# A flag from the maxima of the weights' low bits, and casts moved from VectorE and GpSimd to ScalarE

### Which function is being tuned?

```python
n   = LN(x);  normed = n * rsqrt(max(sum(n*n), 1e-12))
sim = einsum('bnd,bmd->bnm', normed, normed)
counter = softplus(sum(relu(sim), -1) @ W1 + b1)
x = x + LN(concat([n, counter]) @ W2)
a = LN(x)
h = silu(a @ w1.T * s1) * (a @ w2.T * s2)      # 128 -> 512
h = gelu(h @ h1.T * t1)                        # 512 -> 512, exact gelu
h = gelu(h @ h2.T * t2)                        # 512 -> 512
x = x + LN(h @ w3.T * s3)                      # 512 -> 128
```

### What was edited?

The flag becomes the maximum over the lower 16 bits of every float32 weight, taken by VectorE straight from the loaded weights (`weights_rest`), and summed over partitions by one small matmul. The low parts `w_lo` are still made, later in the program, and only the copy of the feed-forward that uses them waits for them. ScalarE makes the high parts of the up weights and of h1, and the scaled parts of h1; GpSimd keeps those of h2 and w3. The up weights need no scaled part, as `a_hi` and `a_lo` now carry a factor of 4096. The high part of the gated product is cast on ScalarE and all its low halves are made on VectorE. `gate` writes to a buffer of its own with four turns instead of over the loaded weights. Twelve of 28 warm-up matmuls go, one table load of ScalarE fewer is written, and the order of the work on all engines changes.

```diff
+        gate_f = sb("gate_f", [P, 4, GW])
-        w_his = sb("w_his", [P, NS * 512], F16)
+        w_his = sb("w_his", [P, NS * 512 - 2 * HID], F16)
...
+            def weights_rest(i):
+                c, w = parts[i]
+                loaded = [s for c0, c1, s in blocks if c0 <= c < c1][0]
+                dve.wait_ge(loaded, 16)
+                s = step(nc.vector.tensor_reduce(lo_most[:, i:i + 1], wf[:].bitcast(U16)[:, 2 * c:2 * (c + w):2],
+                                                 AX.X, ALU.max))
+                if i == len(parts) - 1:
+                    dve.wait_ge(vec_step, s)
+                    nc.vector.tensor_reduce(lo_any[:], lo_most[:], AX.X, ALU.max).then_inc(lo_any_ready, 1)
...
+            def weights_high(i):          # ScalarE; weights_scaled likewise, into w_his
+                c, loaded = act_high[i]
+                act.wait_ge(loaded, 16)
+                nc.scalar.activation(w_hi[:, c:c + 1024], wf[:, c:c + 1024], ACT.Copy,
+                                     scale=W_SCALE).then_inc(w_hi_act, 1)
...
-                nc.gpsimd.tensor_scalar(ho_hi[:, g % BG, m], gate_tile(n), 1.0 / LO_SCALE, 0.0,
-                                        ALU.mult, ALU.add).then_inc(up_hi_ready, 1)
+                nc.scalar.activation(ho_hi[:, g % BG, m], gate_tile(n), ACT.Copy,
+                                     scale=1.0 / LO_SCALE).then_inc(up_hi_ready, 1)
...
             keep_busy(WARM_UP)
-            keep_busy(12)
...
             similarity(0, [4])
             similarity(0, [5])
+            counter(0)
+            n_transpose(2)
             n_transpose(3)
             similarity(0, [6])
             similarity(0, [7])
-            counter(0)
-            similarity(1, [0])
-            similarity(1, [1])
             attn_data(0)
             attn_data(1)
+            similarity(1, [0])
+            flag_total()
             counter(1)
...
-            attn_counter(1)
-            counter(2)
-            counter(3)
-            weights_gram()
-            a_transpose(0)
-            attn_data(2)
-            flag_total()
-            weights_made()
             with pe.If(flag_value() == 0):
                 ffn(False)
...
             # ScalarE
             relu_sums(1, [7])
-            z_size(2)
-            softplus_exp(2)
-            z_positive(2)
+            a_high(0)
             softplus_ln(2)
-            z_size(3)
-            softplus_exp(3)
-            a_high(0)
-            softplus_ln(3)
             nc.scalar.preload_act_table_set("silu_and_others")
             silu(0, [0])
...
             # VectorE, feed-forward of groups 0 and 1
+            softplus_low(2)
+            weights_low(1)
             softplus_sum(3)
+            weights_low(2)
...
+            weights_low(3)
...
+            weights_low(4)
...
+            weights_low(5)
```

More of the change, by code:

```diff
@@ L27 @@
 I32 = mybir.dt.int32
+U16 = mybir.dt.uint16
 P = 128
@@ L35 @@
 WARM_UP = 16
+A_SCALE = 4096.0
 GT = 4
@@ L216, in build, with scaled @@
         parts = [(c, min(1024, c1 - c)) for c0, c1, _ in blocks for c in range(c0, c1, 1024)]
[L218 to L227, removed]
+        act_high = [(c, loaded) for c0, c1, loaded in blocks[:2] for c in range(c0, c1, 1024)]
         pool_high = [(c, loaded) for c0, c1, loaded in blocks[2:] for c in range(c0, c1, 512)]
+        def scaled(c):
+            return c - 2 * HID
         def hid_index(layer, g, m):
@@ L260, in gate_tile @@
         def gate_tile(n):
[L262 removed]
+            return gate_f[:, n % 4]
         def row_bank(g):
@@ L507, in a_high @@
                 act.wait_ge(aT_ready, g + 1)
-                nc.scalar.copy(a_hi[:, g], row_bank(g)).then_inc(a_hi_ready, 1)
+                nc.scalar.activation(a_hi[:, g], row_bank(g), ACT.Copy, scale=A_SCALE).then_inc(a_hi_ready, 1)
             def silu(g, ms):
@@ L517, in silu, with up_hi @@
                                          scale=colk[:, m:m + 1]).then_inc(silu_done, 1)
+            def up_hi(g, m):
+                n = M * g + m
+                act.wait_ge(gate_done, n + 1)
+                if g >= BG:
+                    act.wait_ge(down_ready, g - BG + 1)
+                nc.scalar.activation(ho_hi[:, g % BG, m], gate_tile(n), ACT.Copy,
+                                     scale=1.0 / LO_SCALE).then_inc(up_hi_ready, 1)
             def gelu(layer, g, ms=range(M)):
@@ L538, in _ @@
             n_high(1)
+            weights_high(0)
             relu_sums(0, [0])
+            relu_sums(0, [1])
             root(2)
-            relu_sums(0, [1])
             root(3)
             relu_sums(0, [2])
+            attn_weights_high()
             relu_sums(0, [3])
-            attn_weights_high()
+            weights_scaled(1)
             relu_sums(0, [4])
             relu_sums(0, [5])
+            z_size(0)
             n_high(2)
             n_high(3)
-            relu_sums(0, [6])
@@ L551, in _ @@
-            relu_sums(0, [7])
-            z_size(0)
             nc.scalar.preload_act_table_set("natural_log_exp_and_others")
             softplus_exp(0)
+            relu_sums(0, [6])
             z_positive(0)
+            relu_sums(0, [7])
+            softplus_ln(0)
             relu_sums(1, [0])
-            softplus_ln(0)
+            z_size(1)
+            softplus_exp(1)
+            z_positive(1)
+            softplus_ln(1)
             relu_sums(1, [1])
-            z_size(1)
             relu_sums(1, [2])
-            softplus_exp(1)
+            weights_scaled(2)
@@ L575, in _ @@
-            a_high(0)
-            softplus_ln(3)
             nc.scalar.preload_act_table_set("silu_and_others")
             silu(0, [0])
-            z_positive(3)
[L580 to L585, removed]
+            z_positive(2)
+            silu(0, [1])
+            a_high(1)
+            silu(0, [2])
+            up_hi(0, 0)
+            up_hi(0, 1)
+            silu(0, [3])
+            z_size(3)
@@ L586, in _ @@
+            silu(1, [0])
+            up_hi(0, 2)
+            silu(1, [1])
+            up_hi(0, 3)
+            z_positive(3)
             silu(1, [2])
             silu(1, [3])
+            nc.scalar.preload_act_table_set("natural_log_exp_and_others")
+            softplus_exp(3)
+            softplus_ln(3)
             nc.scalar.preload_act_table_set("gelu_and_others")
@@ L590, in _ @@
             gelu(0, 0, [1])
+            up_hi(1, 0)
+            up_hi(1, 1)
+            up_hi(1, 2)
             gelu(0, 0, [2])
+            up_hi(1, 3)
             gelu(0, 0, [3])
@@ L608, in _ @@
             silu(2, [3])
-            nc.scalar.preload_act_table_set("gelu_and_others")
-            gelu(1, 1, [1])
-            nc.scalar.preload_act_table_set("silu_and_others")
+            up_hi(2, 0)
+            up_hi(2, 1)
+            up_hi(2, 2)
+            up_hi(2, 3)
             silu(3, [0])
@@ L621, in _ @@
             gelu(0, 2, [0])
+            up_hi(3, 0)
             gelu(0, 2, [1])
+            up_hi(3, 1)
             gelu(0, 2, [2])
+            up_hi(3, 2)
+            up_hi(3, 3)
             gelu(0, 2, [3])
@@ L681, in counter @@
                     pe.wait_ge(z_read, g - 1)
+                elif i:
+                    pe.wait_ge(flag_ready, 1)
                 pe.wait_ge(relu_done, (g + 1) * GT)
@@ L725, in a_transpose, with product @@
                 mm.then_inc(aT_ready, 1)
-            def product(dst, w_col, hi, lo, first, last, general):
+            def product(dst, w_col, w_for_lo, hi, lo, first, last, general):
                 w = slice(w_col, w_col + P)
@@ L732, in product, with low_parts @@
                     nc.tensor.matmul(dst, w_lo[:, w], hi, start=False, stop=False)
-                return nc.tensor.matmul(dst, w_his[:, w], lo, start=False, stop=last)
+                return nc.tensor.matmul(dst, w_for_lo, lo, start=False, stop=last)
+            def low_parts(general, off):
+                if general:
+                    pe.wait_ge(w_lo_ready, sum(c < off for c, _ in parts))
             def up(g, general, ms=range(M)):
+                low_parts(general, off_hid[0])
+                pe.wait_ge(w_hi_act, 1)
                 pe.wait_ge(a_hi_ready, g + 1)
@@ L742, in up @@
                         pe.wait_ge(gate_done, n - 1)
+                    else:
+                        pe.wait_ge(relu_done, B * NR)
                     for j in range(2):
-                        product(up_bank(m, j), off_up + j * HID + m * P, a_hi[:, g], a_lo[:, g],
+                        c = off_up + j * HID + m * P
+                        product(up_bank(m, j), c, w_hi[:, c:c + P], a_hi[:, g], a_lo[:, g],
                                 True, True, general).then_inc(up_ready, 1)
@@ L748, in hidden @@
                 src_hi, src_lo = ((ho_hi, ho_lo), (he_hi, he_lo))[layer]
+                low_parts(general, off_hid[layer] + M * HID)
+                if layer == 0:
+                    pe.wait_ge(w_hi_act, len(act_high))
+                    pe.wait_ge(w_his_act, len(act_high) - 1)
```

(109 more changed lines are left out.)

156 lines of the change are left out of this document (55 added, 101 removed).

### What did one profiled run look like?

One profiled execution on the slowest core, in us unless ns is written; L12 is line 12 of the kernel. 1 busy time (PEld: TensorE's weight loads), 2 busy tenths in 40 slices (PEclk: granted clock), 3 DMA queues, 4 the chain that ended last, 5 costly groups with the idle time before them and its releaser, 6 DMA issues.

```text
span 146.9 us, 2385 instructions
## 1 busy us (share of the span) xinstructions
PE 127.9 (87%) x778; PEld 66.6 (45%) x778; DVE 110.0 (75%) x347; ACT 97.1 (66%) x153; POOL 71.2 (48%) x96
## 2 busy tenths in 40 slices
PE   6979947999989769989999987999999999999700
PEld 2443414466529725335444443474644444455500
DVE  0967895964979849999999954786899854338681
ACT  3125771399986966349577668699997677773700
POOL 2000999991043234979501995039089980001930
PEclk9999995599999968999999999999999999999975
DMA  4799100000000000000000000000000010000033
GB/s 142 238 329 385 52 0 0 0 4 0 0 2 4 0 0 0 0 4 4 0 0 0 0 4 0 0 0 0 4 0 2 0 71 0 0 4 0 0 125 98
DMA packets 3757, 5.43 MB, mean 37 GB/s; under 512 B 416, under 2 KB 1824, under 8 KB 3744
## 3 DMA queue, kind: packets, MB, share of 16 engines
q1 hardware_dynamic: 3744, 5.25, 10.3%
HBM read 4.20 MB, written 1.05 MB: 36 GB/s over the span
## 4 chain that ended last, share of the span: by engine, by line
PE 33%; ACT 20%; DVE 20%; POOL 15%; issue 9%; DVEq 0%; POOLq 0%; ACTq 0%
POOL nrm L334 8%; PE ps_two L730 8%; PE ps_two L733 8%; PE ps_row L872 5%; ACT relu_sink L473 5%; DVE wf L1054 3%; POOL rstd L325 3%; DVE stats L938 3%; ACT silu_f L516 2%; PE ps_up L730 2%; PE ps_up L733 2%; PE ps_up L664 2%; ACT z_abs L487 2%; DVE ho_lo L1061 2%; POOL y L334 2%
## 5 line engine op out<-in xcount | busy, mean ns | idle before, releaser
L325 POOL TENSOR_TENSOR rstd<-base,neg_half 128x4 f32<-128x4 f32 x11 | 13.2, 1203 | 34.8 <-DVE base L947 34.8
L730 PE MATMUL ps_two<-ho_hi,w_hi 128*128 128x512 f16 x64 | 24.3, 379 | 1.1 <-DVE ho_lo L1061 0.7
L730 PE MATMUL ps_two<-he_hi,w_hi 128*128 128x512 f16 x64 | 24.3, 379 | 0.0
L733 PE MATMUL ps_two<-he_lo,w_his 128*128 128x512 f16 x64 | 24.3, 379 | 0.0
L733 PE MATMUL ps_two<-ho_lo,w_his 128*128 128x512 f16 x64 | 24.2, 379 | 0.0
L531 ACT ACTIVATE gelu_f<-ps_two,colk 128x512 f32<-128x512 f32 x32 | 21.8, 682 | 0.0
L473 ACT ACTIVATE relu_sink<-ps_up 128x1024 f32<-128x1024 f32 x16 | 16.4, 1026 | 5.7 <-PE ps_up L666 5.6
L380 POOL TENSOR_SCALAR ho_hi<-wf 128x512 f16<-128x512 f32 x16 | 11.4, 723 | 15.2 <-PE ps_two L782 11.8
L527 ACT ACTIVATE ho_hi<-ps_two,colk 128x512 f16<-128x512 f32 x16 | 11.0, 687 | 8.5 <-PE ps_two L733 8.4
L1054 DVE SCALAR_TENSOR_TENSOR wf<-ps_up,colk,silu_f 128x512 f32<-128x512 f32 x16 | 11.6, 744 | 6.6 <-PE ps_up L733 4.7
L516 ACT ACTIVATE silu_f<-ps_up,colk 128x512 f32<-128x512 f32 x16 | 10.7, 687 | 8.0 <-PE ps_up L733 7.9
(11 more groups left out here) (129 smaller groups left out, 275.9 us busy)
## 6 DMA issues: line engine op xcount, KB each, us to landing
wf<-h_w SPq DMA_DIRECT2D x2, 1024.0 KB, 9.6
x<-data SPq DMA_DIRECT2D x4, 256.0 KB, 3.7
wf<-up_w SPq DMA_DIRECT2D x1, 512.0 KB, 5.9
out<-x SPq DMA_DIRECT2D x2, 256.0 KB, 2.0
out<-x SPq DMA_DIRECT2D x4, 128.0 KB, 2.8
wf<-w_w SPq DMA_DIRECT2D x1, 256.0 KB, 10.8
aw<-attn_w SPq DMA_DIRECT2D x1, 128.0 KB, 4.4
ident<-identity SPq DMA_DIRECT2D x1, 64.0 KB, 3.4
```

Of the source, the lines that this page charges most:

```text
L325: nc.gpsimd.tensor_tensor(rstd[:, n - 1, g], base[:, n - 1, g], neg_half[:, 0:GT], ALU.pow).then_inc(rstd_ready[n], 1)
L730: nc.tensor.matmul(dst, w_hi[:, w], hi, start=first, stop=False)
L733: return nc.tensor.matmul(dst, w_his[:, w], lo, start=False, stop=last)
```

### How fast was the old version?

| what | before |
|---|---|
| median of 3 executions | 147.8 us (146.62 to 148.04) |
| the profiled execution: its own time, its span | 148.85 us, 146.9 us |
| TensorE busy | 127.9 us, 87% |
| VectorE busy | 110.0 us, 75% |
| ScalarE busy | 97.1 us, 66% |
| GpSimd busy | 71.2 us, 48% |
| chain that ended last, by engine | TensorE 33%, ScalarE 20%, VectorE 20%, GpSimd 15%, issue 9% |

### What was predicted before the run?

The prediction took a 10.2 us gap between attention and a feed-forward with TensorE nearly full as the time to win. It summed 147.8 - 8 + 2 + 1.5 = 143.3, said 143.0 us, between 138.0 and 147.5 us.

### Did it help?

The kernel now needs 3.6% less time.

| | before | after |
|---|---|---|
| median | 147.67 us (146.62 to 148.04, 4 runs) | 141.84 us (141.13 to 142.80, 4 runs) |
| ratio to before, 95% interval | | 0.964 (0.957 to 0.971) |
| the profiled execution: its own time, its span | 148.85 us, 146.9 us | 142.80 us, 141.0 us |
| TensorE / VectorE / ScalarE / GpSimd busy | 127.9 / 110.0 / 97.1 / 71.2 us | 122.3 / 110.6 / 107.6 / 46.8 us |

The change makes the kernel 5.8 us faster by the medians. All ratios here compare undisturbed executions alone (of 25 of the kernel before, the 12 from 145.51 to 147.55 us), so a ratio can differ a little from that of the medians, and the traced execution of the kernel before, 148.85 us, is not one of them.

The account below looks back on a forecast made before the run.

Parts of the forecast that it names:

- The time and the side: Whole kernel: 143.0 us; chances 0.74 for faster by over 1%, 0.14 for within 1%, 0.12 for slower by over 1%.
- The stretch between attention and feed-forward, -8 us: From the last similarity group's start to the first feed-forward product: 10.2 us shrinks to about 2 us, -8 us.
- the 2 us that were to remain: Left of the 10.2 us before the first feed-forward product, for the last sums, the transpose and two casts.
- the reason given first: In the 10.2 us gap, squaring, summing and reading back low halves as a flag; VectorE's bit maxima come much earlier.
- the second cause: In the same gap, ScalarE does softplus for groups 2 and 3 before casting a_hi(0); the change puts the cast first.
- The attention stage, +2 us for ScalarE's casts: Five casts of 1024 columns, about 5 us on nearly full ScalarE, part going into earlier idle time: +2 us.
- zero for warm-ups and rows together: The shorter warm-up and the rows normalised without a weight block between them count as zero together.
- The feed-forward, +1.5 us: VectorE gets low weights and four more low halves, about 11 us, mostly hidden: +1.5 us.
- The other side, VectorE's 11 us coming out whole at 150.5 us: VectorE already limits the first batch: +9 instead of +1.5 us, ending at 150.5 us; slower by over 1% had chance 0.12.

### Why was the prediction right, and which of its steps were not?

**The main cause.** The gain needs the new order of the work around the similarity: with three steps of it undone nothing is left, though the new flag and the moved casts stay. With three things put back into the changed kernel (the 12 warm-ups, softplus of groups 2 and 3 ahead of the cast of `a_hi(0)`, the high part of group 0 that the first product reads, on ScalarE, and the h2 and w3 weights prepared ahead of softplus of group 0) it took 147.63 us, against 147.67 us before and 141.84 us with the change. The largest part is the softplus order: with that alone put back it took 144.76 us, 2.9 us more. The early weights alone gave 143.14 us and the warm-ups alone 142.20 us, both too close to the change to be told from it; the three single steps add up to 4.6 us and together cost 5.8 us. This does not price the new flag and the moved casts at nothing. TensorE's own new order stayed in that kernel and made the early weights dearer (the last similarity ended at 46.05 us, against 43.90 us before, and the stretch behind it took 6.5 us, against 8.7 us). And a flag made from the low parts needs the weights early, so the new flag may be a condition of the new order.

**The time and the side** (143.0 us forecast, 141.84 us measured) came out, but that the total came so close is luck: one term of the sum was off by 3.4 us one way, another by 5.8 us the other way.

**The stretch between attention and feed-forward, -8 us.** It measured -4.6 us, 8.7 us to 4.1 us from the end of the last similarity. The forecast counted from the start of the last group of similarity matmuls; so counted it went from 10.2 us to 5.6 us, and not to the 2 us that were to remain, since VectorE still finishes group 1's residual and moments ahead of `a_lo(0)`. It was off by 3.4 us, and the reason given first for it fell as the main one: the flag was named first, but the kernel before with the test left out took 0.995 of its time (0.988 to 1.003). The chain shows why: ScalarE had softplus of groups 2 and 3 to do, and cast `a_hi(0)` only at 50.1 us; the flag added the last 1.25 us. The forecast did name that softplus as the second cause, and with its order put back 2.3 us of the 4.6 us went: the stretch took 6.5 us. By the traces the other half is about 1 us each of the flag's wait and of the attention of group 1, which TensorE now does ahead of the last similarity; the forecast had no term for the latter.

**The attention stage, +2 us for ScalarE's casts and zero for warm-ups and rows together.** It measured -3.8 us: the wrong sign, and with 5.8 us the largest miss of the sum. The casts cost what was forecast (five at 1.05 us), and ScalarE is full in that stage (15.65 of 16 us between 17 and 33 us). But in the kernel before TensorE had been waiting 2.9 us for group 3's rows and then ran at the half clock (0.79 granted between 17 and 33 us, 1.00 after), and the similarity had started 1.2 us later. About 1 us of the 3.8 us may be a longer stretch at the half clock in the one traced execution of before: without the test, with the same order, that stretch was 3.4 us long instead of 6.8 us and the last similarity ended 1.1 us earlier. The rows are not worth anything by themselves, though: the kernel before with these rows normalised first took 1.006 of its time, since TensorE then waited the same 2.9 us for softplus of group 0, which stood behind GpSimd's weights.

**The feed-forward, +1.5 us.** It measured +2.2 us in the first batch and +0.3 us after it. The mechanism holds: the low weights now lie in the stretch where VectorE is full, and TensorE's work hides most of them. With the h2 and w3 weights moved early again the first batch took 52.7 us instead of 56.2 us, but in a trace without the 3.4 us at the half clock with which the batch starts in the changed kernel; with the weights late, the gated products cast on GpSimd and no half clock there it took 55.3 us.

**Terms that the sum lacked.** ScalarE also got the 16 casts of the gated products (9.4 us in total), and VectorE the maxima (6.5 us). The first are worth little: with them on GpSimd the changed kernel took 142.26 us. The second were not tested alone.

**The other side, VectorE's 11 us coming out whole at 150.5 us,** did not happen in the change. A kernel close to it was as slow, 151.82 us: the kernel before with group 3's rows first, with the test left out and with the low weights moved into the feed-forward, but with its other orders and its casts on GpSimd. Its trace shows another way to that time than VectorE's total, though: two blocks of low weights took 1.9 us each, against 1.24 us in the changed kernel, and stood ahead of the low half of softplus of group 3, for which TensorE waited 3.5 us and after which it ran 3.4 us at the half clock.

What stays open: whether the new order would pay with the old flag. That wasn't run. In the trace of before the old flag needs all low parts and the matmuls behind the last similarity, the last of which runs at 50.49 us, so `a_hi(0)` cast earlier would meet the branch as the next wait.

### What carries over to other kernels?

A stretch in which one thing looks guilty often holds several chains that end close to each other (here the second normalisation, softplus ahead of a cast, and the flag, all between 48.5 and 51.4 us): taking one away buys only the distance to the next. Undo parts of the finished change, singly and together: one part alone (the softplus order) showed 2.9 us here, two showed nothing clear, and the three together showed the whole 5.8 us. Work that is moved "later" should be looked up in the stage it moves to: with low weights moved into it the first batch took 3.5 us longer in one order of engines (56.2 against 52.7 us) and 7.9 us longer in another (62.0 against 54.1 us). Compare the granted clock before two traces are compared by stages: in both of these pairs the slower trace had stretches at the half clock in that batch and the faster one had none.

### What was not expected of the hardware?

GpSimd and VectorE slow each other by far more than their busy shares suggest. Four normalisations on GpSimd took 1.75 us while VectorE ran statistics and short steps, 1.83 us while it took maxima, and 4.34 us while it cast weights and made a block of low parts. One cast of 512 columns took 0.62 us at its quickest and 1.47 to 1.58 us beside VectorE's low weights, and a block of those rose from 1.21 us (the middle value in the changed kernel) to 1.63 us beside GpSimd's casts.

The Trainium skill, "SBUF — State Buffer", section Terms, says that the two engines arbitrate for a shared pair of ports which one instruction holds exclusively, so that the loser "fully blocks". The traces agree in kind: the low weights and GpSimd's casts lengthened each other. The Trainium skill, "GPSIMD Engine Reference", section Key points, ties this to VectorE instructions in a two-port mode or with two SBUF inputs. The traces agree: the low weights read two SBUF tensors, the maxima one, and of these two only the first stretched GpSimd's work (1.47 to 1.58 us for a cast of 0.62 us, against 1.83 us for normalisations of 1.75 us).
